# Adding the key mask with a matmul into the score bank instead of with a VectorE pass

**Profiler page.** How to read it: one execution, slowest core, us unless ns; L and a number is a source line. 1 busy time by engine, 2 the same in 40 slices (tenths; PEclk the granted TensorE clock), 3 DMA queues, 4 the chain that set the end, 5 groups by cost and what they waited for, 6 DMA issues and landing times. The chain is left out here.

```text
span 2016.1 us, 50639 instructions
## 1 busy us (share of the span) xinstructions
PE 1899.3 (94%) x18654; PEld 1644.1 (82%) x18654; DVE 1443.3 (72%) x3163; ACT 1291.5 (64%) x3129; POOL 598.3 (30%) x740
## 2 busy tenths in 40 slices
PE   7799998999999999999999999999999998898998
PEld 6677777898888888888887887887888877777786
DVE  5688875546555555555589899999999974677775
ACT  4577776556656565566566666666666663777775
POOL 3233230000000000000076677777776730000000
PEclk8899999999999999999999999999999997999999
DMA  5444442201101001000102000000100002443441
GB/s 159 151 148 142 125 134 68 92 25 61 28 21 28 17 22 29 21 24 21 42 25 59 20 20 26 23 23 18 30 22 19 22 14 69 126 128 120 128 134 56
DMA packets 111774, 123.02 MB, mean 61 GB/s; under 512 B 45964, under 2 KB 101420, under 8 KB 111532
## 3 DMA queue, kind: packets, MB, share of 16 engines
q1 hardware_dynamic: 111244, 119.26, 20.0%
q10 hardware_dynamic: 288, 0.51, 0.1%
HBM read 82.29 MB, written 37.45 MB: 59 GB/s over the span
## 5 line engine op out<-in xcount | busy, mean ns | idle before, releaser
L645 ACT ACTIVATE L_P<-PS,MX 100x361 f32<-100x361 f32 x512 | 252.6, 565 | 126.8 <-DVE MX L775 126.8
L775 DVE TENSOR_REDUCE MX<-PS 100x2 f32<-100x722 f32 x256 | 219.9, 901 | 52.9 <-PE PS L525 52.7
L537 PE MATMUL PP<-CON,L_P 100*128 100x100 f32 x1536 | 180.8, 254 | 26.7 <-DVE L_PT L782 22.1
L1544 ACT ACTIVATE wide_V<-PJ 105x512 f32<-105x512 f32 (+1 forms) x143 | 84.1, 594 | 165.5 <-PE PJ L1375 165.5
L1579 ACT ACTIVATE wide_P<-wide_P,MX 100x361 f32<-100x361 f32 x256 | 149.9, 588 | 59.6 <-DVE MX L1717 57.8
L537 PEld LDWEIGHTS PP<-CON,L_P 100*128 100x128 f32 x1536 | 148.5, 142 | 47.4 <-ACT L_P L645 33.9
L1579 ACT ACTIVATE wide_P<-PS,MX 100x361 f32<-100x361 f32 x256 | 140.4, 563 | 70.0 <-DVE MX L1722 70.0
L1442 PEld LDWEIGHTS PS<-CON,wide_P 100*128 100x128 f32 x1536 | 159.6, 140 | 29.4 <-ACT wide_P L1579 8.1
L1442 PE MATMUL PS<-CON,wide_P 100*128 100x100 f32 x1536 | 176.9, 250 | 4.1 <-ACT wide_P L1579 3.1
L1938 POOL TENSOR_TENSOR wide_AC<-wide_T,wide_COSM 128x362 f32<-128x362 f32 x128 | 133.2, 1041 | 155.2 <-issue 155.2
L1455 PEld LDWEIGHTS PP<-wide_PT,wide_V 128*64 128x64 f32 (+1 forms) x3072 | 137.0, 137 | 38.1 <-issue 38.0
(11 more groups left out here) (252 smaller groups left out, 5627.2 us busy)
## 6 DMA issues: line engine op xcount, KB each, us to landing
strips<-L_KS SPq DMA_DIRECT2D x256, 90.5 KB
L_KA<-strips SPq DMA_DIRECT2D x64, 362.0 KB, 3.1
wide_RB<-recip SPq DMA_DIRECT2D x128, 100.0 KB, 2.8
C<-ctx_t SPq DMA_DIRECT2D x32, 361.0 KB, 3.1
kept<-L_CTH SPq DMA_DIRECT2D x16, 361.0 KB, 4.8
kept<-L_CTL SPq DMA_DIRECT2D x16, 361.0 KB, 5.4
L_CTH<-kept SPq DMA_DIRECT2D x16, 361.0 KB, 4.2
L_CTL<-kept SPq DMA_DIRECT2D x16, 361.0 KB, 5.0
```

The costliest lines, as they stand in the source:

```text
L537: last = nc.tensor.transpose(PPB[:, n, SQ * t:SQ * t + SQ], P[:, (4 * g + 2 * i + n) % 8, 128 * t:128 * t + 128], ident[0:SQ, 0:SQ])
L645: nc.scalar.activation(P[:, (4 * g + j) % 8, 0:SK], PSB[0:SQ, j, 0:SK], ACT.Exp, bias=MX[:, s % 2, 4 * q + j:4 * q + j + 1], scale=1.0).th ...
L775: nc.vector.tensor_reduce(MX[:, s % 2, 4 * q + 2 * i:4 * q + 2 * i + 2], PSB[0:SQ, 2 * i:2 * i + 2, 0:SK], AX.X, ALU.max, negate=True).the ...
L1544: nc.scalar.activation(V[0:r, 1024 * t + 512 * part:1024 * t + 512 * part + 512], bank(key)[0:r, 0:512], ACT.Copy).then_inc(Z["v_taken"], 1)
```

**Starting point.**

| what | value |
|---|---|
| time, median of 3 runs (lowest to highest) | 2019.18 us (2018.0 to 2021.67) |
| profiled execution: its own time, its span | 2018.0 us, 2016.1 us |
| busy over the span: PE, DVE, ACT, POOL | 94%, 72%, 64%, 30% |
| scores of L1 and L2 (L1435), first and last start | 472.5 to 1665.6 us |
| first and last pass with the mask bias (L1717) | 1058.5 to 1666.8 us |
| the pass with the bias (L1717), in all | 256 instructions, 121.5 us busy |
| ScalarE's exponential (L1579): from P in SBUF, from the score bank | 588 ns, 563 ns |
| three key and query joins of a slot (L1679), one after the other, from 1318.22 us | 1.25 us |

**Reference program.**

```python
def rope(x):                                   # interleaved pairs
    x1, x2 = (x[..., 0::2], x[..., 1::2])
    r1 = x1 * cos - x2 * sin
    r2 = x2 * cos + x1 * sin
    return jnp.stack([r1, r2], axis=-1).reshape(B, S, H, D)
...
# layer L2: 16 sequences, 16 heads of 64, 100 queries, 361 keys, width 256
q = rope((x @ Wq).reshape(B, Sq, H, Dh)) / sqrt(Dh)
k = rope((ctx @ Wk).reshape(B, Skv, H, Dh))
v = (ctx @ Wv).reshape(B, Skv, H, Dh)
scores = jnp.einsum('bhqd,bhkd->bhqk', q, k)
scores = jnp.where(mask[:, None, None, :], scores, -1000000000.0)
attn = jax.nn.softmax(scores, axis=-1)
x = x + jnp.einsum('bhqk,bhkd->bqhd', attn, v).reshape(B, Sq, H * Dh) @ Wo
y = layer_norm(x) * ln_gamma + ln_beta
...
x = L0(x, ctx)          # 16 heads of 16, then a feed-forward part
x = L1(x, ctx)          # 16 heads of 64, no mask, no rope
x = L2(x, ctx, mask)    # the layer above
x = L3(x, ctx)          # 16 heads of 16
```

**Change tried.** The bias pass goes. For each head pair of L2 TensorE starts the accumulation in each of the two score banks with one more matmul, FILL by MNEG: FILL holds 1e9 in two rows of each half (a high part and the rest), MNEG is the mask minus 1 in f32r, so that 0 or -1e9 is put into the bank before the three products are added. VectorE then takes the maxima of L2 as it does in L1, with one TENSOR_REDUCE over both banks of a pair (the line that is L1722 before), and ScalarE reads the bank. The tables of cosine and sine times mask, kept for two sequences before and made in slots 1, 2 and 3 of the sequence two ahead, have one copy now and are made in one go, with MNEG, ahead of GpSimd's other work in slot 0 of the sequence before.

```diff
--- before.py
+++ after.py
@@ -1182,7 +1182,7 @@
                   "inverse", "inverse_turned", "scaled", "added", "o_high", "o_low", "wo_high", "wo_low",
                   "x_stats", "x_moments", "x_square", "x_squares", "x_power", "x_rstd", "x_normed",
                   "p_stats", "p_moments", "p_power", "p_rstd", "centred", "posted",
-                  "copied", "shuffled", "rotated", "joined", "m_float", "m_bias", "m_tables", "w_high", "w_low", "padded")}
+                  "copied", "shuffled", "rotated", "joined", "m_float", "m_tables", "w_high", "w_low", "padded")}
             mask_in = [sem(f"wide_mask{n}_in") for n in range(2)]
             wo2_in = sem("wide_wo2_in")
             recip_out, recip_in = sem("wide_recip_out"), sem("wide_recip_in")
@@ -1201,9 +1201,10 @@
             V = local("V", [128, KV_TILES * 1024])
             T32 = local("T32", [128, NT, SKE])
             SH, AC = local("SH", [128, NB, SKE]), local("AC", [128, NB, SKE])
-            COSM, SINM = local("COSM", [128, 2, SKE]), local("SINM", [128, 2, SKE])
+            COSM, SINM = local("COSM", [128, SKE]), local("SINM", [128, SKE])
             M8 = local("M8", [128, 2, SKE], u8)
-            MB = local("MB", [SQ, 2, SKE])
+            MNEG = local("MNEG", [128, 2, SKE], f32r)
+            FILL = local("FILL", [128, SQ], f32r)
             XN = local("XN", [SQ, 2, E])
             XTH, XTL = local("XTH", [128, KE, 2 * SQ], f32r), local("XTL", [128, KE, 2 * SQ], f32r)
             P = local("P", [SQ, 4, SKP])
@@ -1346,7 +1347,7 @@
                                 sp.wait_ge(Z["w_low"], 9)
                                 weights("K")
                             if d == 0 and rope(s) and s + 2 < NS:
-                                sp.wait_ge(Z["m_bias"], s - B + 1)
+                                sp.wait_ge(Z["m_tables"], s - B + 1)
                                 mask(s + 2)
                             if (s, d) == (B, 0):
                                 sp.wait_ge(Z["w_low"], len(CHUNKS))
@@ -1428,11 +1429,16 @@
                         pe.wait_ge(Z["q_low"], q_no(s, p))
                         if g >= 2:
                             pe.wait_ge(*unloaded(g - 2))
+                        if rope(s):
+                            pe.wait_ge(Z["m_tables"], s - B + 1)
                         q = slice(SQ * v, SQ * v + SQ)
                         halves = [(n, slice(64 * n, 64 * n + 64)) for n in range(2)]
+                        if rope(s):
+                            for n, r in halves:
+                                nc.tensor.matmul(score_bank(g, n)[0:SQ, 0:SKE], FILL[r, :], MNEG[r, v, :], start=True, stop=False)
                         for m, (Q_, K_) in enumerate(((QH, KH), (QH, KL), (QL, KH))):
                             for n, r in halves:
-                                last = nc.tensor.matmul(score_bank(g, n)[0:SQ, 0:SKE], Q_[r, q_slot(s, p), q], K_[r, p, :], start=m == 0, stop=m == 2)
+                                last = nc.tensor.matmul(score_bank(g, n)[0:SQ, 0:SKE], Q_[r, q_slot(s, p), q], K_[r, p, :], start=m == 0 and not rope(s), stop=m == 2)
                         last.then_inc(Z["scored"], 1)
 
                     def turn(g):
@@ -1575,9 +1581,8 @@
                         act.wait_ge(Z["maxed"], g + 1)
                         if g >= 2:
                             act.wait_ge(Z["turned"], 2 * (g - 2) + 2)
-                        src, sign = (P[:, (2 * g + i) % 4, 0:SK], -1.0) if rope(s) else (score_bank(g, i)[0:SQ, 0:SK], 1.0)
-                        nc.scalar.activation(P[:, (2 * g + i) % 4, 0:SK], src, ACT.Exp, bias=MX[:, s % 2, h:h + 1],
-                                             scale=sign, accum_out=DEN[:, s % 2, h:h + 1]).then_inc(Z["exped"], 1)
+                        nc.scalar.activation(P[:, (2 * g + i) % 4, 0:SK], score_bank(g, i)[0:SQ, 0:SK], ACT.Exp, bias=MX[:, s % 2, h:h + 1],
+                                             scale=1.0, accum_out=DEN[:, s % 2, h:h + 1]).then_inc(Z["exped"], 1)
 
                     def unload(g):
                         act.wait_ge(Z["turned"], 2 * g + 2)
@@ -1709,16 +1714,6 @@
                     def maximum(g):
                         s, p = divmod(g, HP)
                         dve.wait_ge(Z["scored"], g + 1)
-                        if rope(s):
-                            dve.wait_ge(Z["m_bias"], s - B + 1)
-                            dve.wait_ge(Z["turned"], 2 * (g - 2) + 2)
-                            for i in range(2):
-                                h = 2 * p + i
-                                last = nc.vector.tensor_tensor_reduce(out=P[:, (2 * g + i) % 4, 0:SK], in0=score_bank(g, i)[0:SQ, 0:SK], in1=MB[:, s % 2, 0:SK],
-                                                                      scale=-1.0, scalar=3e38, op0=ALU.add, op1=ALU.min,
-                                                                      accum_out=MX[:, s % 2, h:h + 1])
-                            last.then_inc(Z["maxed"], 1)
-                            return
                         nc.vector.tensor_reduce(MX[:, s % 2, 2 * p:2 * p + 2], PSB[0:SQ, 2 * (g % 2):2 * (g % 2) + 2, 0:SK], AX.X, ALU.max, negate=True).then_inc(Z["maxed"], 1)
 
                     def unload(g):
@@ -1797,7 +1792,8 @@
                     nc.vector.memset(RD[:, :], 1.0)
                     for half in (CTH2, CTL2):
                         nc.vector.memset(half[:, :, :, SK:SKE].bitcast(fp32), 0.0)
-                    nc.vector.memset(P[:, :, SK:SKP], 0.0).then_inc(Z["padded"], 1)
+                    nc.vector.memset(P[:, :, SK:SKP], 0.0)
+                    nc.vector.tensor_copy(FILL[:, :], CON[:, C_FILL:C_FILL + SQ]).then_inc(Z["padded"], 1)
                     for v in range(2):
                         x_stats(0, v)
                     x_moments(0)
@@ -1902,34 +1898,26 @@
                         pool.wait_ge(Z["p_power"], m)
                         nc.gpsimd.tensor_tensor(RS[:, 3:4], EV[:, 3:4], HALF[:, 3:4], ALU.pow).then_inc(Z["p_rstd"], 1)
 
-                    def mask_bias(s):
-                        slot = s % 2
+                    def tables(s):
+                        m, slot = s - B + 1, s % 2
                         pool.wait_ge(mask_in[slot], 16 * ((s - B) // 2 + 1))
                         if s - B >= 2:
-                            pool.wait_ge(Z["maxed"], HP * (s - 1))
-                        nc.gpsimd.tensor_scalar(MB[:, slot, :], M8[0:SQ, slot, :], -1.0, 1e9, ALU.add, ALU.mult).then_inc(Z["m_bias"], 1)
-
-                    def keep(s):
-                        slot = s % 2
-                        pool.wait_ge(mask_in[slot], 16 * ((s - B) // 2 + 1))
-                        nc.gpsimd.tensor_copy(SINM[:, slot, :], M8[:, slot, :]).then_inc(Z["m_float"], 1)
-
-                    def table(s, out, src):
-                        slot = s % 2
-                        pool.wait_ge(Z["m_float"], s - B + 1)
-                        if out is SINM:
-                            pool.wait_ge(Z["m_tables"], 2 * (s - B) + 1)
-                        nc.gpsimd.tensor_tensor(out[:, slot, :], src, SINM[:, slot, :], ALU.mult).then_inc(Z["m_tables"], 1)
+                            pool.wait_ge(Z["scored"], HP * (s - 1))
+                        keep = MNEG[:, slot, :].bitcast(fp32)
+                        nc.gpsimd.tensor_copy(MNEG[:, slot, :], M8[:, slot, :]).then_inc(Z["m_float"], 1)
+                        pool.wait_ge(Z["m_float"], m)
+                        nc.gpsimd.tensor_tensor(COSM[:, :], cos, keep, ALU.mult)
+                        nc.gpsimd.tensor_tensor(SINM[:, :], sin, keep, ALU.mult)
+                        nc.gpsimd.tensor_scalar(MNEG[:, slot, :], keep, -1.0, None, ALU.add).then_inc(Z["m_tables"], 1)
+                        pool.wait_ge(Z["m_tables"], m)
 
                     def rotate(key):
                         r = turn_no[key]
                         slot, n = r % NB, SKE if key[0] == "K" else 2 * SQ
-                        src, ac, sh, c, t = T32[:, r % NT, 0:n], AC[:, slot, 0:n], SH[:, slot, 0:n], COSM[:, key[1] % 2, :], SINM[:, key[1] % 2, :]
+                        src, ac, sh, c, t = T32[:, r % NT, 0:n], AC[:, slot, 0:n], SH[:, slot, 0:n], COSM[:, :], SINM[:, :]
                         if key[0] == "Q":
                             src, ac, sh = [x.rearrange("p (v q) -> p v q", v=2) for x in (src, ac, sh)]
                             c, t = [x[:, 0:SQ].unsqueeze(1).to_broadcast([128, 2, SQ]) for x in (cos, sin)]
-                        if key[0] == "K":
-                            pool.wait_ge(Z["m_tables"], 2 * (key[1] - B + 1))
                         pool.wait_ge(Z["copied"], r + 1)
                         if r >= NB:
                             k2 = turns[r - NB]
@@ -1949,6 +1937,8 @@
                     x_rstd(0)
                     x_rstd(2)
                     for s, d in SLOTS:
+                        if d == 0 and s + 1 < NS and rope(s + 1):
+                            tables(s + 1)
```

(9 more changed lines are left out.)

**Predicted.** In L2 neither TensorE nor VectorE was taken to bound alone. VectorE's relief -11 us, GpSimd's moved work -4 and half of the matmuls' 22 us, +11, gave net -4: 2015 us, 2001 to 2029 in 8 of 10 cases.

**Outcome.** New time over old: 1.0086, so slower.

| | before | after |
|---|---|---|
| median (lowest to highest) of 10 runs each | 2018.84 us (2016.67 to 2022.43) | 2035.49 us (2030.72 to 2044.81) |
| span of the profiled execution | 2016.1 us | 2030.2 us |
| ratio of the times, 95% interval | | 1.0086, 1.0069 to 1.0101 |

What follows compares the result with a forecast made beforehand.

Steps and rivals of the forecast that it cites:

- faster the likeliest: Whole kernel: faster by over 0.2% had chance 0.47, within 0.2% 0.26, slower 0.27.
- GpSimd's work stays, but moves to where it idled: L2: table work overlaps VectorE's joins in one slot in four instead of two, taking 4 us off DVE.
- VectorE's relief, -11 us counted nearly whole: L2: reduction at 0.86 us a pair replaces bias pass at 0.95, saving 11 us, as maxima hardly waited for scores.
- The matmuls: L2: one more matmul pair per head pair, 22 us of PE, about half hidden in idle time or under DVE: +11.
- The strongest rival: L2: PE takes its 22 us in full, VectorE's 11 return only in part, about 2033 us; slower overall had 0.27.
- The load of L2: L2 before the change: 81 head pairs in 400 us, 4.94 us a pair.
- the 0.39 us a pair: L2: most that VectorE's load and waits cost above PE's 4.55 us a pair, 50 us over 128 pairs.
- The floor of TensorE with the mask matmuls: L2: extra matmuls lift PE's floor to 4.72 us a head pair, still under 4.94.

**Why the prediction was wrong.**

The prediction was 2015 us, in a range of 2001 to 2029, with faster the likeliest; measured are 2035.49 us against 2018.84. In what follows the old pass is VectorE's pass that adds the bias and takes the maxima, the new one the TENSOR_REDUCE in its place; the joins are VectorE's sums of the two rotated products of a key.

**The main cause: the change made an old wait of TensorE for GpSimd longer.** In slot 1 of every second sequence of L2 the second pair of scores needs the low part of a query that GpSimd takes behind two key rotations. The kernel before already stood there for 1.13 us; after the change it stood for 2.29 us in a slot like it, and in the last one for 3.04 us, where the profile names GpSimd's low part of the query as what ended the wait. Moving that one low part ahead of the two rotations, with all else of the change kept, took the changed kernel from 2035.49 to 2008.97 us, 26.5 us; the slots with this wait gave back 27.6 us in all, the seven others of each eight took 1.0 more. The same move in the kernel before took 12.4 us (2018.8 to 2006.42). The difference, 14 us by these medians and 19 us by the ratios to the kernel before (the changed kernel's fell from 1.0086 to 0.9938, that of the kernel before from 1 to 0.9944), against the measured 17, is what the change added to this wait. The slots themselves say the same: those with the wait took 17.6 us more in all than before, of which 2.7 are the mask matmuls' own (with the query early, such a slot takes 10.82 us in the changed kernel and 10.49 in the one before). With the wait out of both, the two kernels stand level (2008.97 and 2006.42 us; ratios to the kernel before 0.9938 and 0.9944, with intervals of 0.0024 either way).

**What made the wait longer, two things together.** The tables of cosine and sine times mask are now made in one block ahead of the rotations in slot 0, and in it a multiply of 0.97 us took 2.71 us and the last step 1.49 us, so that the block lasted from 1300.05 to 1305.71. The block alone, with VectorE's old pass, changed nothing (2021.61 us, ratio 1.0003); the new pass with the tables left in their old slots left that wait at its old length too (1.94 us from pair to pair, 1.95 before, 3.28 in the changed kernel). Only with both did it grow. (The kernel with the block alone writes the bias as f32, where the change writes fp32r: 0.68 and 1.49 us in the two slots looked at, so 0.8 of the 2.6 us between the two blocks is that.) In the slot looked at ScalarE's copy of the key was done at 1303.73 us, and its rotation began at 1305.79, behind the block, 2.06 us later. The 1.74 us by which the multiply was held and the 0.8 us of the last step together are more than that and neither is, so by this estimate from one slot both had a part, the held multiply the larger. Part of what the wait costs is TensorE's clock: of two passes that stood alike, one went on at full clock and took 13.40 us for the slot, the other was granted 0.68 of it for the next 3.4 us and took 14.91 us. It fits that the runs spread more: 2030.72 to 2044.81 us, against 2016.67 to 2022.43 before and 2005.97 to 2011.62 with the query early. The Trainium skill, TensorE: Matmul & The Clock Gate, section "HAM oscillation — how this bites in real kernels", describes such a fall of the clock behind a wait in the middle of a kernel; the trace agrees that it happens, in four of eight like places (mean granted clock of the slot 0.89 in three and 0.79 in one, 1.00 in the others).

**The step that failed: "GpSimd's work stays, but moves to where it idled", worth -4 us.** Its idle time before the rotations of slot 0 was real (3.05 us in one such slot), but it was looked at only for what it does to VectorE's joins. What lay behind it on the same engine, and who waits for that, was not followed. The row that gave the warning was to be had: TensorE's idle 1.13 us ahead of that pair, put down to "issue", ended 0.1 us after GpSimd's low part of the query did (1304.53 and 1304.63 us). The -4 us were mis-sized elsewhere as well: against the changed kernel with the tables put back into their old slots (2029.97 us), the move gained 13.9 us in seven slots of eight and lost 17.7 in the one with the wait.

**VectorE's relief, -11 us counted nearly whole: wrong in size and in who gets it.** The difference of the two passes was read rightly (0.86 us a pair of heads after, as forecast). But VectorE and GpSimd hold each other up where both work on SBUF, and which of the two loses went with the pass. With the old pass VectorE pays: its joins take 709 ns and GpSimd's multiply of a query 613. With the new one GpSimd pays: joins 523 to 577 ns, the multiply 987 to 1192 on average, in all kernels run that had it (in the changed kernel one multiply in four takes 2.2 us, the others 0.6 to 0.9). VectorE then waits for GpSimd (20.5 us in 400 after, no such wait before). With the tables in their old places and no matmul added, the kernel with the lighter pass was slower than the one before, 2025.43 us, ratio 1.0023, though part of that may be GpSimd's dearer mask step (2.27 us on average where it took 0.56). Only where the low part of the query was early, on both sides, and again without the matmuls, did it gain: 2000.02 against 2006.42 us (ratios 0.9894 and 0.9944), 6 to 10 us, and there it came together with the move of the tables.

**The matmuls: right.** They start 0.17 us apart as read, 22 us of work; half was forecast to land in idle time, +11. Leaving them out gave 9 us with the query early and 4.5 us with the tables put back. With the query early half of the slots took nearly all of the 0.34 us that two pairs of them amount to (0.27 to 0.33) and the other half 0.06 at most. The strongest rival, that TensorE pays all 22 us and the time becomes 2033, gave nearly the measured time for a reason that is not the one: the changed kernel with another order has all its matmuls, has TensorE busy 398.8 of 400 us, and is 26.5 us faster.

**A reading that was off, of little weight.** The load of L2 was put at 4.94 us a pair of heads, from 162 passes counted in 400 us; by the starts of the score matmuls it was 4.84 (610.2 us for 126 pairs), so there was less to gain than the 0.39 us a pair that were counted. The floor of TensorE with the mask matmuls, put at 4.72, came out: with the query early the changed kernel takes 4.73 us a pair (596.2 us for 126).

**What stays open.** Why the joins are the slower ones behind the custom pass and GpSimd's multiply behind the reduction isn't settled. The runs show that it goes with the pass; a kernel that keeps the reduction and changes only the moment at which the joins start was not run. Nor was a kernel run that tells the held multiply and the dearer last step of the block apart.

**What to carry to other kernels.**

When work moves on an engine that is not the limit, follow what stands behind it in that engine's order to the engine that is, and ask how late each result may be: an "issue" wait whose end falls just behind another engine's write may be a dependency with no slack. A slot-by-slot comparison of a periodic kernel finds such a place at once: here one slot in eight lost 17.6 us and the seven others gained 4.9. And compare with the order mended on both sides; moving one instruction of GpSimd ahead of two rotations gave the kernel before 12.4 us, more than the 9 us that the mask matmuls cost.

**What the runs showed of the hardware.**

- GpSimd can be held while VectorE runs tensor operations with two inputs from SBUF. The low part of the query next to a TENSOR_REDUCE out of PSUM took 0.54 us, as it does alone; a multiply that met the joins took 2.71 us for 0.97, others 2.20 us for 0.61. Not every meeting does it: in the changed kernel with the query early, a multiply begun under a TENSOR_REDUCE that the joins followed at once took 2.18 us (from 1167.11 us), and one that met a join with VectorE idle ahead of it took 0.61 (from 1150.10). The Trainium skill, GPSIMD Engine Reference, section "8. Key points", says that the two share their SBUF interfaces, with contention where a VectorE instruction has two SBUF inputs; the trace agrees. That the side that pays changes with the pass ahead of the joins was not expected: a join and a query multiply take 709 and 613 ns on average with the old pass, 555 and 1063 ns with the new.
- GpSimd's last step of the block, which writes mask minus 1 in place as fp32r, took 1.49 us; the like step that writes MB in place as f32, with one operation more, took 0.59 us, and the cast of the mask from uint8 to fp32r 0.49 us. Mask minus 1 made from uint8 in one step, written as fp32r, took 1.13 us.
- A wait of 2.3 us on TensorE, with the same work ahead of it and behind it, was followed by a lower granted clock in some passes (0.68, then 0.84) and not in others (1.00), and cost 1.5 us more where it was.
